# Start addresses of the experts' buffers at multiples of 256 bytes

### What is the reference?

```python
# content: (2, 2048, 256), 16 heads of 16
Q, K, V = content @ Wq, content @ Wk, content @ Wv
alpha = softmax(Q K^T / 4, axis=-1)            # over all keys
alpha = where(causal, alpha, 0)                # masked after the softmax
x = layernorm(content + alpha @ V)
# experts: 8, top 2, hidden size 1024
logits = h @ router_weight.T ; probs = softmax(logits)
topk_probs, selected = top_k(probs, 2)         # then normalised to sum 1
pre  = einsum('ech,edh->ecd', expert_inputs, ff_pre_act_weight)
gate = einsum('ech,edh->ecd', expert_inputs, gate_weight)
expert_out = einsum('ecd,ehd->ech', pre * silu(gate), ff_post_act_weight)
out = zeros.at[token].add(expert_out * weight)
x = layernorm(x + out)
```

### What was edited?

Three places are changed. In front of `v_all`, the first buffer that the attention and later the experts' stage lay out from the left, a filler is allocated if the address is not a multiple of 256 bytes per partition. In front of `stats` and `x_sb` at the right end the same is done. Buffers laid over old ones start at multiples of 256 instead of 32.

```diff
+        LINE = 256
+
+        def fill_line(name, at, side="left"):
+
+            if at % LINE:
+                ctx.enter_context(nc.sbuf_tensor(name, [P, (LINE - at % LINE if side == "left" else at % LINE) // 4], FP32, side=side))
+
+        fill_line("fill_left", nc.sbuf_base)
         att = ctx.enter_context(ExitStack())
         v_at = nc.sbuf_base
         v_all = sb(att, "v_all", [P, NH, NT, HD])
...
+        fill_line("fill_right", nc.sbuf_top, "right")
         stats = ctx.enter_context(nc.sbuf_tensor("stats", [P, TT, 6], FP32, side="right"))
         x_sb = ctx.enter_context(nc.sbuf_tensor("x_sb", [P, TT, D], FP32, side="right"))
         x_at = nc.sbuf_top
...
-                spot[where] = -(-spot[where] // 32) * 32
+                spot[where] = -(-spot[where] // LINE) * LINE
```

### What did one profiled run look like?

One profiled execution on the slowest core, in us unless ns is written; L12 is line 12 of the kernel. 1 busy time (PEld: TensorE's weight loads), 2 busy tenths in 40 slices (PEclk: granted clock), 3 DMA queues, 4 the chain that ended last, 5 costly groups with the idle time before them and its releaser, 6 DMA issues. The chain is left out here.

```text
span 1793.4 us, 31580 instructions
## 1 busy us (share of the span) xinstructions
PE 1655.7 (92%) x10818; PEld 1007.6 (56%) x10818; DVE 1158.8 (65%) x2181; ACT 1288.2 (72%) x1485; POOL 303.3 (17%) x295
## 2 busy tenths in 40 slices
PE   8989999999999999999999976499999999999996
PEld 6733333333333333333333333488988998889985
DVE  7858686868686867677777766635454454545475
ACT  8889999999999999999999975323343242433424
POOL 2000000000000000000000010134424425344244
PEclk9989999999999999999999998799999999999998
DMA  5740101000100001010101006023222314323143
GB/s 192 233 165 22 31 23 30 24 27 26 27 27 26 27 23 30 21 33 18 36 18 35 18 24 229 16 61 69 61 64 58 105 15 110 70 56 105 13 129 117
DMA packets 74775, 108.19 MB, mean 60 GB/s; under 512 B 10811, under 2 KB 59748, under 8 KB 74705
## 3 DMA queue, kind: packets, MB, share of 16 engines
q1 hardware_dynamic: 59792, 89.36, 15.6%
q0 software_dynamic: 14880, 17.82, 5.6%
q10 hardware_dynamic: 32, 0.07, 0.0%
HBM read 75.77 MB, written 35.91 MB: 62 GB/s over the span
## 5 line engine op out<-in xcount | busy, mean ns | idle before, releaser
L761 ACT ACTIVATE probs<-scores 128x1536 f32<-128x1536 f32 (+1 forms) x384 | 520.6, 1379 | 21.6 <-PE scores L688 16.3
L802 DVE TENSOR_REDUCE sums<-expq 128x1 f32<-128x1408 f32 (+6 forms) x448 | 347.6, 829 | 12.8 <-ACT expq L767 12.8
L688 PE MATMUL scores<-aq,ak 98*128 98x512 bf16 (+3 forms) x1280 | 303.6, 352 | 42.0 <-ACT probs L761 19.6
L704 PE MATMUL o_ps<-probs,vh 128*32 128x512 f32 (+3 forms) x2560 | 339.1, 542 | 0.0
L1457 ACT ACTIVATE gate<-up_ps 128x512 f32<-128x512 f32 x128 | 76.6, 599 | 331.8 <-PE up_ps L1271 331.6
L688 PE MATMUL scores<-ak,aq 98*128 98x512 bf16 (+3 forms) x1184 | 263.9, 342 | 17.0 <-ACT probs L761 9.0
L767 ACT ACTIVATE expq<-scores 128x1536 f32<-128x1536 f32 x192 | 274.7, 1448 | 2.0
L688 PEld LDWEIGHTS scores<-ak,aq 98*128 98x128 bf16 x1184 | 91.0, 98 | 238.3 <-ACT expq L767 94.6
L789 DVE TENSOR_TENSOR hidden<-probs,after 128x384 f32<-128x384 f32 x128 | 71.0, 555 | 235.8 <-ACT probs L761 235.8
L688 PEld LDWEIGHTS scores<-aq,ak 98*128 98x128 bf16 x1280 | 96.6, 98 | 214.9 <-ACT probs L761 73.2
L1271 PE MATMUL up_ps<-xeT_hi,wup_hi 128*128 128x512 f32 x512 | 204.5, 399 | 4.1 <-issue 2.6
(11 more groups left out here) (254 smaller groups left out, 2582.0 us busy)
## 6 DMA issues: line engine op xcount, KB each, us to landing
raw<-w_T SPq DMA_DIRECT2D x16, 1024.0 KB, 7.1
split_dram<-parts SPq DMA_DIRECT2D x48, 256.0 KB, 3.0
aq<-split_dram SPq DMA_DIRECT2D x192, 64.0 KB
raw<-wg_T SPq DMA_DIRECT2D x8, 1024.0 KB, 5.0
ak<-split_dram SPq DMA_DIRECT2D x32, 192.0 KB
xT<-x_T SPq DMA_DIRECT2D x8, 512.0 KB, 4.6
ak<-split_dram SPq DMA_DIRECT2D x32, 128.0 KB
x_sb<-x_tok SPq DMA_DIRECT2D x1, 4096.0 KB, 15.6
```

Source lines behind the costliest of these rows:

```text
L688: last = nc.tensor.matmul(dst[:, at:at + w], still, moving[0:KS, lo:lo + w], start=True, stop=True, skip_group_check=True)
L704: last = nc.tensor.matmul(dst[32 * r:32 * r + 32, BLK - w:BLK], vh[j % 2][:, k, :], probs[:, m % P_RING, at:at + w], start=first, stop=Tru ...
L761: last = nc.scalar.activation(probs[:, m % P_RING, 0:w], src[:, 0:w], ACT.Exp, scale=HD ** -0.5)
L802: last = nc.vector.tensor_reduce(sums[:, j % 2, col:col + 1], expq[:, n % X_RING, at:at + w], AX.X, ALU.add)
```

### How fast was the old version?

| | |
|---|---|
| median of 3 runs (lowest to highest) | 1796.47 us (1795.34 to 1797.11) |
| the profiled execution | 1795.19 us, span 1793.4 us |
| mean granted TensorE clock | 0.979 |
| TensorE matmul busy | 1655.7 us (92%) |
| ScalarE busy | 1288.2 us (72%) |
| VectorE busy | 1158.8 us (65%) |
| GpSimd busy | 303.3 us (17%) |
| chain that ended last: L1271, L1286 | 22%, 10% of the span |

### What was expected?

The prediction took TensorE to bound the kernel from about 1160 us on, with the attention ahead. Its one gain, 1,536 up matmuls x 7 ns = 11 us, gave 1796.5 - 11 = 1785.5 us, range 1754 to 1803 us.

### Faster or slower?

Run time stayed within half a per cent, down by 0.18%.

| | before | after |
|---|---|---|
| median of 12 runs each (lowest to highest) | 1796.04 us (1794.91 to 1797.92) | 1792.95 us (1791.66 to 1794.38) |
| ratio, 95% interval | | 0.9982 (0.9974 to 0.9989) |
| span of the profiled execution | 1793.4 us | 1792.6 us |
| TensorE matmul, ScalarE busy | 1655.7, 1288.2 us | 1654.8, 1288.7 us |

The account below looks back on a forecast made before the run.

Parts of the forecast that it names:

- TensorE's pace in the experts bounds the kernel: From about 1160 us on, TensorE is busy for all 80.00 us of both expert stretches; VectorE and ScalarE below half.
- The excess over the column count: Expert matmuls: up 233 ns against 213, down 113 against 107; about 31 and 10 us, some 41 us in all.
- The term of the up product: Experts' up matmuls: alignment takes about 7 ns of the 20 ns excess from each of 1,536, 11 us.
- The term of the 256-wide matmuls: Experts' down matmuls: alignment gives back some, all or nothing of the excess; the forecast sum counts no gain from them.
- The excess of the down product: Experts' 1,584 down matmuls: 113 ns each, read from 9 matmuls, against 107 ns; about 10 us in all.
- operands that straddle memory lines: Expert matmuls: if straddling causes the excess of some 41 us, alignment gives back some or all of it.
- All these operands are equally unaligned: Expert operands: `wup`, `w2`, `y` about 160 bytes past a multiple of 256, `xeT` odd too; trace can't tell the cause.
- The case that the pace doesn't depend on the address: Expert matmuls: alignment gives nothing, 1796.5 us, nearly as likely; chance of within 0.2% is 0.38.
- The danger to the attention: Attention: if `probs` writes or reads slow by 1%, 1,070 us grow by 11 us, to 1807 us; slower overall: chance 0.18.

### Why the prediction failed

The main cause of the measured outcome: the change put the two operands of every expert matmul at distance 0. Distance means the start of the moving operand (`xeT` in the up product, `w2` in the down product) less that of the stationary one (`wup`, `mid2`), modulo 256 bytes. That takes 6.4 ns from each of the 1,536 matmuls that are 512 wide, and adds some 2 to 7 ns to each of those that are 256 wide. With distance 0 set for the up product alone (only `xeT` and the buffers behind it moved) the kernel took 1789.25 us, 8.1 us less than the one before by the ratio 0.9955 (1797.10 us beside it); with distance 0 set for the down product alone (only `mid2`, with `x_sb` and `stats`, moved) it took 1802.09 us, 5.2 us more by the ratio 1.0029. Their sum is -2.9 us, and the measured change is -3.2 us (1796.04 to 1792.95 us; 2.0 to 4.7 us by the interval).

- TensorE's pace in the experts bounds the kernel, and VectorE and ScalarE are hidden there: right. In the stretch from 1200 to 1360 us TensorE was busy throughout in both kernels.
- The excess over the column count depends on addresses: right. The wide up matmuls went from 233 to 227 ns, against 213 ns for 512 columns at 2.4 GHz.
- The term of the up product, 7 ns of the 20, 11 us: near in size, though the 7 ns was a guess that no row gave. It measured 22.40 to 21.79 us for 96 matmuls, 6.4 ns each, and 1,536 x 6.4 ns = 9.8 us.
- The term of the 256-wide matmuls, put at no change: this is the step that failed. They were only allowed to become faster or stay, and became slower. In the chain of waits eleven of the fifteen full groups of the down product (96 matmuls each) went from 11.30 to 11.52 us and four from 10.89 to 11.52 us, 11 x 0.21 + 4 x 0.63 = 4.8 us; the three short ones (48 matmuls each) add 0.3 us, the three narrow up products 3 x 0.31 = 0.9 us. These 6.0 us against 9.8 us leave 3.8 us, near the measured 3.2 us. The last 96 matmuls of the down product lie in a line of their own and are in neither count.
- The excess of the down product, read as 113 ns each and some 10 us in all: too small. The nine matmuls that were read lie in one of the four fast groups (10.89 us for 96); the other eleven ran at 11.30 us, 118 ns each, so the fifteen full groups and three short ones together were about 16 us over the column count at 2.4 GHz. The 288 up matmuls that are 256 wide were left out.
- The reason behind it, operands that straddle memory lines, so that alignment can't hurt: wrong. With all four operands 32 bytes off a multiple of 256 the groups took 21.80 and 11.52 us, the same as with all four on one. With `w2` and `xeT` 64 bytes off and the others on it the kernel took 1790.74 us (ratio 0.9967 against the changed kernel's 0.9982, with overlapping intervals), so being off a multiple of 256 didn't cost it. What counts in the main is the distance between the moving and the stationary operand, whatever the two addresses:

| distance, bytes | up, 512 wide, x96 | up, 256 wide, x96 | down, 256 wide, x96 | placements behind it (stationary/moving) |
|---|---|---|---|---|
| 0 | 21.79 us | 11.52 us | 11.52 us | 0/0 and 32/32 |
| 32 | 22.40 us | 11.20 or 11.21 us, in one run 11.31 us | 11.20 us | up 32/64 and 0/32; down 224/0 and 0/32 |
| 64 | 21.98 us | 11.31 us | 11.30 or 10.89 us | up 0/64; down 224/32 and 0/64 |
| -32 (or 224) | 22.40 us | 11.35 us | not tried | up 32/0 |

- "All these operands are equally unaligned", with `wup` and `w2` about 160 bytes past a multiple of 256: wrong. They started at 32, `xeT` at 64 and `mid2` at 224, so the two products had different distances, 32 and 64, and were bound to answer differently. The sizes had been added up, with the first address taken for a multiple of 256, which it isn't (16512 bytes, 128 past one). The 256-wide up product (11.21 us) beside the 256-wide down product (11.30 or 10.89 us) in the trace of before already showed that equal widths don't run equally.
- The case that the pace doesn't depend on the address, 1796.5 us, given as nearly as likely: its number came nearer than the forecast, but not for its reason. Both paces moved, and the two effects mostly cancelled.
- The danger to the attention, from `probs` moving to 32 bytes past a multiple of 256: it did move (from 64), and nothing followed. The writes took 1379 ns before and after, and ScalarE was busy 393.82 and 393.80 of the 400 us from 200 to 600 us. That product's stationary operand `vh` moved by the same amount, so the distance to `probs` stayed.

What is shown is that the relative position of the two operands sets the pace of the 512-wide fp32r streams to 0.03 us in 22 us, over six placements and but for the first group after a pause, and moves that of the 256-wide ones. It doesn't fix the latter wholly: with its own two addresses unchanged, and only `mid2`, `x_sb` and `stats` moved, the 256-wide up product went from 11.21 to 11.31 us; and with only `xeT`, `gate` and `mid` moved, the short down groups went from 5.66 to 5.44 us. Modulo 256 is what the addresses fit: two placements of the down product whose full distances differ by 256 bytes ran at 11.52 us, while distances of 0, 32 and 64 gave different paces. A pattern that repeats every 128 bytes would fit as well.

That the reads of the next weights and of the moving operand collide in the memory is the likely mechanism, since weight loads run under the matmuls for nine tenths of the time (72 of 80 us). A second sign is that the mean weight load of the 256-wide products took 192 ns at distance 0 and 187 to 188 ns at the others, in the up product and in the down product each by its own distance; but the loads of the 512-wide product took 188 to 189 ns at all distances, so they don't show its gain. The mechanism is inferred: no run took the weight loads away. The Trainium skill, page "SBUF — State Buffer", section "Who interferes with whom", states that TensorE has two read ports, one for the moving operand and one for the weights, which are independent, and that TensorE never waits on anyone. By that, where the two operands lie should not matter to the pace, and the runs here don't agree: with the same instructions and one operand moved by 32 bytes, 96 matmuls took 21.79 or 22.40 us. The same page of the Trainium skill, section "Door 1: The DMA port swizzle", gives lines of 16 bytes. Every operand here starts at a multiple of 32, so by that rule none starts inside a line; the equal paces with all operands at 0 and with all at 32 agree with it, and the differences between distances need another source.

Open stays why the down product at distance 64 has two paces, 10.89 and 11.30 us, in one run and with one set of addresses. At distance 0 and 32 it has one. Open too are distances other than these four, and why the first up product starts anywhere from 1170.0 to 1172.6 us in the eight profiles. The three latest starts (1171.7, 1172.5 and 1172.6 us) belong to the three kernels with distance 0 in the up product, but in one of them, the kernel with `xeT`, `gate` and `mid` alone moved, nothing that is used before that moment had moved; so they are taken as scatter between executions, of which one was profiled for each kernel. The 2.4 us between before and after are the larger part of why the two profiled spans differ by only 0.8 us.

### What carries over to other kernels?

Where TensorE streams fp32 operands with a weight load before each matmul, list the start of the stationary and of the moving operand modulo 256 from the allocator, and tune their distance for each product and width by itself; a common alignment is just one distance, and here it was the best of those tried for 512 columns and the worst for 256. Then measure again, as moving one product's buffers also moved the 256-wide pace of another by up to 4%. Read the pace from start to start, or from the pieces of the chain of waits, since TensorE shows 100% busy at every pace. When a layout change moves the time little, look for two products that answer in opposite directions: here keeping the gain and leaving out the loss was worth 8.1 us instead of 3.2 us, with intervals that don't overlap (5.6 to 10.4 and 2.0 to 4.7 us).

### What did the runs show of the hardware?

- One matmul 512 wide took 227 ns, 229 ns or 233 ns (21.79, 21.98 and 22.40 us for 96) at the full granted clock, by placement alone; one 256 wide 113, 117, 118 or 120 ns.
- The best placement depends on the width: distance 0 is the fastest tried for 512 columns (21.79 us for 96) and the slowest for 256 (11.52 us).
- At distance 0 both widths exceed the column count at 2.4 GHz by about the same 13 to 14 ns (227 against 213 ns, 120 against 107 ns); at distance 32 the wide one exceeds it by 20 ns and the narrow one by 10 ns.
- One product with fixed addresses kept one of two paces for a whole group, 10.89 or 11.30 us for 96 matmuls, and changed between groups.
- A 256-wide product changed its pace with its own addresses unchanged when another product's operands moved: 11.21 to 11.31 us for 96 up matmuls, 5.66 to 5.44 us for 48 down matmuls.
- The mean weight load of a 256-wide product took 192 ns at distance 0 and 187 to 188 ns at the others; that of the 512-wide product 188 to 189 ns at all.
